# Sharing a one-hot table's columns among three engines, and adding the residual on VectorE, in two expert stages

## The diff under test

Of a group's 8 column tiles VectorE makes 3, GpSimd 3 (new) and ScalarE 2. `take` is computed first, straight from PSUM, and has a semaphore of its own; `put` follows, and only the first scatter waits for it on GpSimd. In the combination TensorE only transposes the weighted sum; VectorE adds the residual into a ring of 4 pieces of `up` (free by then), ScalarE squares from there, and the closing product reads it. ScalarE weighs 3 of 4 tiles where it weighed 2, VectorE 1 where it weighed 2.

```diff
@@ -1293,7 +1293,7 @@
         place, hi, lo = (s.sb(x, [P, 2 * NT]) for x in ("place", "hi", "lo"))
         row_hot = [s.sb(f"row_hot{v}", [P, 8, P]) for v in range(3)]
         col_hot = [s.sb(f"col_hot{v}", [P, 8, SLOTS]) for v in range(3)]
-        apart = s.sb("apart", [P, 6, SLOTS])
+        apart = s.sb("apart", [P, 4, SLOTS])
         neg_hi, neg_ticket = s.sb("neg_hi", [P, 2 * NT]), s.sb("neg_ticket", [P, 2 * NT])
         inv, pad, owner = (s.sb(x, [P, SLOTS]) for x in ("inv", "pad", "owner"))
         take, put = s.sb("take", [P, SLOTS], I32), s.sb("put", [P, SLOTS], I32)
@@ -1312,6 +1312,7 @@
         wide_ready, loaded, route, shifted, exp_ready, hot_ready, second_ready, count_mm, hi_ready, row_ready, apart_ready, col_ready = (
             s.sem(x) for x in ("wide_ready", "loaded", "route", "shifted", "exp_ready", "hot_ready", "second_ready",
                                "count_mm", "hi_ready", "row_ready", "apart_ready", "col_ready"))
+        pool_ready, taking, residual_ready = (s.sem(x) for x in ("pool_ready", "taking", "residual_ready"))
         inv_mm, table, taken, slot_begun, chosen = (s.sem(x) for x in ("inv_mm", "table", "taken", "slot_begun", "chosen"))
         tok_mm, tok_ready, summed, centered = (s.sem(x) for x in ("tok_mm", "tok_ready", "summed", "centered"))
         row_stored = [s.sem(f"row_stored{v}") for v in range(4)]
@@ -1328,6 +1329,9 @@
         n_loads = 2
         GROUPS = 2 * NT // 8
         parts3 = [range(j, min(j + 3, NT)) for j in range(0, NT, 3)]
+
+        def left(q):
+            return up[:, (q % 4) * CT:(q % 4 + 1) * CT]
 
         @block.sync
         def _(sp):
@@ -1357,7 +1361,16 @@
 
         @block.gpsimd
         def _(pool):
-            pool.wait_ge(table, 2)
+            pool.wait_ge(hi_ready, 2)
+            for g in range(GROUPS):
+                if g >= 3:
+                    pool.wait_ge(inv_mm, g - 2)
+                for n in range(3, 6):
+                    j = 8 * g + n
+                    h = pool.tensor_scalar(col_hot[g % 3][:, n, :], iota[:], hi[:, j:j + 1], ticket[:, j:j + 1],
+                                           ALU.is_equal, ALU.mult)
+                h.then_inc(pool_ready, 1)
+            pool.wait_ge(taking, 1)
             for v in range(4):
                 pool.wait_ge(row_stored[v], 16 * len(parts3[v::4]))
 
@@ -1369,6 +1382,8 @@
                     .then_inc(gathered[t % RING], 16)
 
             def scatter(t):
+                if t == 0:
+                    pool.wait_ge(table, 2)
                 pool.wait_ge(y_ready, t + 2)
                 pool.indirect_dma_start(yrows, bass.IndirectOffsetOnAxis(ap=put[:, t:t + 1], axis=0),
                                         yo[t % RING][:], None).then_inc(scattered[t % RING], 16)
@@ -1394,6 +1409,7 @@
             for g in range(GROUPS):
                 pe.wait_ge(row_ready, g + 1)
                 pe.wait_ge(col_ready, g + 1)
+                pe.wait_ge(pool_ready, g + 1)
                 for n in range(8):
                     r = pe.matmul(ps[1][:, 2, 0:SLOTS], row_hot[g % 3][:, n, :], col_hot[g % 3][:, n, :],
                                   start=(g == 0 and n == 0), stop=(g == GROUPS - 1 and n == 7))
@@ -1438,12 +1454,10 @@
 
             def gather_sum(q):
                 if q >= 4:
-                    pe.wait_ge(closed, q - 3)
+                    pe.wait_ge(residual_ready, q - 3)
                 pe.wait_ge(mixed, q + 1)
                 for a in range(4):
-                    xc = ps[q // 2 % 2][:, q % 2, a * P:(a + 1) * P]
-                    pe.matmul(xc, k["center"][:], xres[:, q * CT + a * P:q * CT + (a + 1) * P], start=True, stop=False)
-                    g = pe.matmul(xc, ya[q % 4][:, a, :], ident[:], start=False, stop=True)
+                    g = pe.transpose(ps[q // 2 % 2][:, q % 2, a * P:(a + 1) * P], ya[q % 4][:, a, :], ident[:])
                 g.then_inc(xc_mm, 1)
 
             def variance(q):
@@ -1490,15 +1504,15 @@
             for g in range(GROUPS):
                 if g >= 2:
                     act.wait_ge(col_ready, g - 1)
-                for n in range(3):
-                    j = 8 * g + 5 + n
-                    act.activation(apart[:, 3 * (g % 2) + n, :], iota[:], ACT.Square, bias=neg_hi[:, j:j + 1]).then_inc(apart_ready, 1)
+                for n in range(2):
+                    j = 8 * g + 6 + n
+                    act.activation(apart[:, 2 * (g % 2) + n, :], iota[:], ACT.Square, bias=neg_hi[:, j:j + 1]).then_inc(apart_ready, 1)
                 if g >= 3:
                     act.wait_ge(inv_mm, g - 2)
-                for n in range(3):
-                    j = 8 * g + 5 + n
-                    act.wait_ge(apart_ready, 3 * g + n + 1)
-                    h = act.activation(col_hot[g % 3][:, 5 + n, :], apart[:, 3 * (g % 2) + n, :], ACT.Relu,
+                for n in range(2):
+                    j = 8 * g + 6 + n
+                    act.wait_ge(apart_ready, 2 * g + n + 1)
+                    h = act.activation(col_hot[g % 3][:, 6 + n, :], apart[:, 2 * (g % 2) + n, :], ACT.Relu,
                                        bias=ticket[:, j:j + 1], scale=neg_ticket[:, j:j + 1])
                 h.then_inc(col_ready, 1)
             centre(20, len(parts))
@@ -1533,14 +1547,14 @@
             def weigh(q):
                 v = q % 4
                 act.wait_ge(y_loaded[v], 32 * (q // 4 + 1))
-                for a in range(2):
+                for a in range(3):
                     j = 4 * q + a
                     z = act.activation(ya[v][:, a, :], ya[v][:, a, :], ACT.Identity, scale=wt[:, 0, j:j + 1])
                 z.then_inc(weighed, 1)
 
             def square(q):
-                act.wait_ge(xc_mm, q + 1)
-                act.activation(sq[q % 3], ps[q // 2 % 2][:, q % 2, :], ACT.Square).then_inc(sq_ready, 1)
+                act.wait_ge(residual_ready, q + 1)
+                act.activation(sq[q % 3], left(q), ACT.Square).then_inc(sq_ready, 1)
 
             def rstd(q):
                 act.wait_ge(var_mm, q + 1)
@@ -1641,7 +1655,7 @@
                     dve.wait_ge(inv_mm, g - 2)
                 dve.tensor_tensor(row_hot[g % 3][:], iota8, lo[:, 8 * g:8 * g + 8]
                                   .rearrange("p (n o) -> p n o", o=1).to_broadcast([P, 8, P]), ALU.is_equal)
-                for n in range(5):
+                for n in range(3):
                     j = 8 * g + n
                     h = dve.tensor_scalar(col_hot[g % 3][:, n, :], iota[:], hi[:, j:j + 1], ticket[:, j:j + 1],
                                           ALU.is_equal, ALU.mult)
@@ -1653,13 +1667,14 @@
             dve.tensor_scalar(up_at[:], owner[:], float(UP), None, ALU.mult)
             dve.tensor_scalar(bias_at[:], owner[:], float(P), None, ALU.mult).then_inc(table, 1)
             dve.wait_ge(inv_mm, GROUPS)
-            then(dve.tensor_copy(inv[:], ps[1][:, 2, 0:SLOTS]))
+            found = ps[1][:, 2, 0:SLOTS]
+            then(dve.tensor_scalar(pad[:], found, T + 0.5, -float(T), ALU.is_gt, ALU.mult))
+            then(dve.tensor_tensor(pad[:], pad[:], found, ALU.add))
+            dve.tensor_scalar(take[:], pad[:], 1.0, 0.0, ALU.subtract, ALU.max).then_inc(taking, 1)
+            then(dve.tensor_copy(inv[:], found))
             then(dve.scalar_tensor_tensor(pad[:], inv[:], 0.5, dump[:], ALU.is_lt, ALU.mult))
             then(dve.tensor_tensor(pad[:], pad[:], inv[:], ALU.add))
-            then(dve.tensor_scalar(put[:], pad[:], 1.0, None, ALU.subtract))
-            then(dve.tensor_scalar(pad[:], inv[:], T + 0.5, -float(T), ALU.is_gt, ALU.mult))
-            then(dve.tensor_tensor(pad[:], pad[:], inv[:], ALU.add))
-            dve.tensor_scalar(take[:], pad[:], 1.0, 0.0, ALU.subtract, ALU.max).then_inc(table, 1)
+            dve.tensor_scalar(put[:], pad[:], 1.0, None, ALU.subtract).then_inc(table, 1)
             dve.wait_ge(exp_ready, 2)
             then(dve.tensor_reduce(small[:, 1, :], over_experts(pr), AX, ALU.add))
             then(dve.reciprocal(small[:, 2, :], small[:, 1, :]))
@@ -1706,7 +1721,7 @@
             def mix(q):
                 v = q % 4
                 dve.wait_ge(y_loaded[v], 32 * (q // 4 + 1))
-                for a in range(2, 4):
+                for a in range(3, 4):
                     j = 4 * q + a
                     z = dve.tensor_scalar(ya[v][:, a, :], ya[v][:, a, :], wt[:, 0, j:j + 1], None, ALU.mult)
                 z.then_inc(half_sum, 1)
@@ -1718,12 +1733,16 @@
                                                  ALU.mult, ALU.add)
                 z.then_inc(mixed, 1)
 
+            def residual(q):
+                dve.wait_ge(xc_mm, q + 1)
+                dve.tensor_tensor(left(q), xres[:, q * CT:(q + 1) * CT], ps[q // 2 % 2][:, q % 2, :], ALU.add) \
+                    .then_inc(residual_ready, 1)
+
             def close(q):
                 dve.wait_ge(rs_ready, q + 1)
-                dve.tensor_tensor(xres[:, q * CT:(q + 1) * CT], ps[q // 2 % 2][:, q % 2, :], rs[q % 3], ALU.mult) \
```

(6 more changed lines are left out.)

## The computation

```python
def _L1_ffn_ref(x, router_w, gate_proj, up_proj, down_proj):
    xf = x.reshape(-1, h)
    logits = xf @ router_w.T
    probs = jax.nn.softmax(logits, axis=-1)
    topk_p, topk_i = jax.lax.top_k(probs, K)
    routing_map = jax.nn.one_hot(topk_i, E, dtype=probs.dtype).sum(axis=1)
    if NORM_TOPK:
        probs = probs / topk_p.sum(-1, keepdims=True)
    weight = probs * routing_map
    g = jnp.einsum('th,ehf->tef', xf, gate_proj)
    u = jnp.einsum('th,ehf->tef', xf, up_proj)
    m = jax.nn.silu(g) * u
    out = jnp.einsum('tef,efh,te->th', m, down_proj, weight)
    return out.reshape(b, s, h)
...
    x = _layernorm(x + _L1_ffn_ref(x, L1_ffn_router_w, L1_ffn_gate_proj, L1_ffn_up_proj, L1_ffn_down_proj), axis=-1)
```

## The kernel as it stood

| what | value |
|---|---|
| median of 3 | 4698.27 us (4696.26 to 4699.99) |
| profiled execution | 4691.46 us, span 4689.1 us, granted clock 0.963 |
| PE, DVE, ACT, POOL busy | 4283.3, 3328.5, 3126.7, 1999.0 us |
| table groups, layer 1 / layer 2 | 1378.7 to 1420.7 us / up to 3041.3 us |
| first gather after the table, layer 1 | 1423.1 us |
| slots, layer 1 | 1423 to about 1780 us |
| combination, layer 1 | loads from 1779.7 us, last closing ends 1842.2 us |

### Its profile

How to read it: one execution, slowest core, us unless ns; L and a number is a source line. 1 busy time by engine, 2 the same in 40 slices (tenths; PEclk the granted TensorE clock), 3 DMA queues, 4 the chain that set the end, 5 groups by cost and what they waited for, 6 DMA issues and landing times. The chain is left out here.

```text
span 4689.1 us, 102271 instructions
## 1 busy us (share of the span) xinstructions
PE 4283.3 (91%) x37599; PEld 2827.0 (60%) x37599; DVE 3328.5 (71%) x5060; ACT 3126.7 (67%) x5723; POOL 1999.0 (43%) x2268
## 2 busy tenths in 40 slices
PE   8989888899979996999999998699979999999888
PEld 6767556556757774444444444566657667776665
DVE  6768777467764335999999995733369966666747
ACT  6878677467774335999999997833368844444356
POOL 4444255114416771555555550077724312212327
PEclk9999899899989998999999999899999999999999
DMA  3000000000021114000000001211130000000110
GB/s 105 3 2 3 2 1 1 1 6 10 3 62 43 53 52 118 1 1 1 1 1 1 1 1 54 81 49 52 52 92 3 3 1 2 1 2 2 58 57 37
DMA packets 123887, 118.84 MB, mean 25 GB/s; under 512 B 19600, under 2 KB 104080, under 8 KB 122640
## 3 DMA queue, kind: packets, MB, share of 16 engines
q1 hardware_dynamic: 106000, 76.62, 5.3%
q0 software_dynamic: 17408, 35.69, 2.5%
HBM read 81.84 MB, written 30.41 MB: 24 GB/s over the span
## 5 line engine op out<-in xcount | busy, mean ns | idle before, releaser
L1367 POOL DMA_INDIRECT L_ffn_xg<-L_ffn_xrows,L_ffn_take x272 | 263.2, 968 | 282.5 <-DVE L_ffn_take L1662 200.3
L2553 POOL TENSOR_TENSOR L_xattn_E<-L_xattn_E,L_xattn_rz 128x1024 f32<-128x1024 f32 x64 | 123.8, 1934 | 471.1 <-DVE L_xattn_rz L2773 471.1
L1373 POOL DMA_INDIRECT L_ffn_yrows<-L_ffn_yo,L_ffn_put x272 | 268.4, 987 | 100.9 <-issue 64.3
L1431 PEld LDWEIGHTS L_ffn_ps<-L_ffn_early_down,L_ffn_mT 128*128 128x128 f32 x1904 | 247.7, 191 | 105.0 <-issue 78.0
L2061 POOL TENSOR_TENSOR L_attn_dn<-L_attn_ex,L_attn_den 128x504 f32<-128x504 f32 x64 | 130.5, 2039 | 354.6 <-issue 264.6
L1411 PE MATMUL L_ffn_ps<-L_ffn_up,L_ffn_xT 128*128 x544 | 260.2, 560 | 17.4 <-DVE L_ffn_xT L1699 6.1
L1431 PE MATMUL L_ffn_ps<-L_ffn_early_down,L_ffn_mT 128*128 x1904 | 259.0, 276 | 2.6 <-DVE L_ffn_yo L1692 1.3
L1856 PE MATMUL L_attn_ps<-L_attn_mix,L_attn_wck 128*128 128x512 f32 x512 | 240.6, 592 | 0.0
L1521 ACT ACTIVATE L_ffn_mT<-L_ffn_ps 128x512 f32<-128x512 f32 x136 | 81.2, 597 | 236.5 <-PE L_ffn_ps L1420 236.5
L1871 PE MATMUL L_attn_ps<-L_attn_rl,L_attn_wcv 128*128 128x512 f32 x512 | 234.4, 600 | 0.0
L1681 DVE TENSOR_TENSOR L_ffn_m<-L_ffn_b,L_ffn_ps 128x512 f32<-128x512 f32 x136 | 93.6, 688 | 187.8 <-PE L_ffn_ps L1411 187.8
(11 more groups left out here) (626 smaller groups left out, 13509.7 us busy)
## 6 DMA issues: line engine op xcount, KB each, us to landing
L_ffn_row_hot<-L_ffn_yrows SPq DMA_DIRECT2D x32, 256.0 KB, 2.9
L_ffn_col_hot<-L_ffn_yrows SPq DMA_DIRECT2D x32, 256.0 KB, 3.3
L_ffn_w<-in_L_ffn_e_W SPq DMA_DIRECT2D x32, 256.0 KB, 4.5
L_ffn_xrows<-L_ffn_xtok SPq DMA_DIRECT2D x42, 192.0 KB, 2.1
L_ffn_xg<-L_ffn_xrows,L_ffn_take POOLq DMA_INDIRECT x272, 2.5
L_ffn_yrows<-L_ffn_yo,L_ffn_put POOLq DMA_INDIRECT x272, 2.3
main_x<-in_xT SPq DMA_DIRECT2D x8, 512.0 KB, 7.3
main_ctx<-in_ctxT SPq DMA_DIRECT2D x4, 1024.0 KB, 11.9
```

The lines of the kernel that those rows point to most:

```text
L1367: pool.indirect_dma_start(xg[t % RING][:], None, xrows, bass.IndirectOffsetOnAxis(ap=take[:, t:t + 1], axis=0)) \
L1373: pool.indirect_dma_start(yrows, bass.IndirectOffsetOnAxis(ap=put[:, t:t + 1], axis=0), yo[t % RING][:], None).then_inc(scattered[t % RING ...
L1431: g = pe.matmul(ps[1][:, 3, 0:P], mT[u][0:rows[a], a * P:(a + 1) * P], down[a][:, bass.ds(at, P)], start=(a == 0), stop=(a == FT - 1))
L2553: pool.tensor_tensor(E[u][:, j], E[u][:, j], rz[u][:, j].rearrange("p (a o) -> p a o", o=1).to_broadcast([P, 8, P]), ALU.mult).then_inc(no ...
```

## On the chip

Run time stayed within half a per cent, up by 0.49%.

The changed kernel takes 4722.5 us (median of 7, 4713.3 to 4726.3) against 4697.5 us before (median of 7, 4695.7 to 4702.8): 25 us more, ratio 1.0049, 95% interval 1.0037 to 1.0061. The profiled execution took 4726.3 us, with a span of 4723.6 us.

The account below looks back on a forecast made before the run. The fullest engine was to bound a table group at about 2.0 us instead of 2.43. Table 13, gather 2 and combination 1 us off 4698 gave 4682 us; with slip allowed, 4684 us, range 4671 to 4699.

Parts of the forecast that it names:

- GpSimd at 0.53 us a column, 1.6 us for three: Table: GpSimd's column of 136 elements priced from 1997 ns for 512 elements, 0.53 us each, 1.6 us for three.
- All four engines fit under about 2.0 us a group: Table: a group of eight columns falls from 2.43 us to under about 2.0 us, saving 0.43 us in 15 groups.
- the rival: Table: GpSimd and VectorE exclude each other on two-tensor operations, 2.7 us a group; slower had chance 0.13.
- The way to slower: Table: rows and GpSimd's columns add up, 9 us more over 32 groups; 4710 us with longer combination; chance 0.13.
- VectorE's and TensorE's share: Table: VectorE with three columns needs 1.93 us a group, as does TensorE without its wait.
- that a shorter table shortens the kernel: Table: the groups' saving comes off the kernel, 6.5 us a stage, 13 us in all.
- The earlier list for the gather, 1 us a stage: Gather: waits for three steps of 0.25 to 0.3 us instead of seven, saving 1 us a stage, 2 in all.
- The combination, 0 to -2 us for both stages: Combination: most turns 3.5 us, about 3.0 where closing comes first; 16 turns near today's 53 us, 0 to -2 us.

## Looking back

### Why the prediction was wrong

The prediction was 4684 us, between 4671 and 4699; 4722.5 us was measured, 25 us more than before instead of 14 less.

**The main cause.** A GpSimd column that began while VectorE ran the row comparison, 1.2 us long in every group and with two tensor operands in SBUF, stood until the comparison was over: all 24 columns that began so ended 0.79 us after it. With the eight that had begun less than 0.2 us ahead of the rows, one column in each of the 32 groups was caught, and took 1.51 to 2.19 us. GpSimd's three columns, 0.82 us each alone, averaged 1.15 us, so a group of the table took 3.44 us in place of 2.43 and the two tables 26.7 us more. Reading one of VectorE's two operands from PSUM, with all engines' shares as in the change, brought the columns back to a median of 0.81 us (at most 1.02) and the kernel from 4722.5 to 4694.8 us, where the kernel before took 4694.8 us in the same runs. Giving GpSimd a private copy of the common operand in SBUF changed nothing (4722.9 us). VectorE was hardly held in turn: in 24 groups the rows began 0.1 to 0.7 us into a column of 0.82 to 0.86 us, and took 1.22 to 1.23 us in 22 of them and 1.42 us in two. Why that is so, and what the two engines share when GpSimd stands, no run shows.

**"GpSimd at 0.53 us a column, 1.6 us for three": wrong.** This is the term that was mis-sized. It scaled 1997 ns for 512 elements down in proportion; at 136 elements an operation of the same name took 0.82 us. As an estimate from these two points, a column costs 0.4 us fixed and 3.1 ns an element. That alone would have removed the gain, since 3 x 0.82 = 2.46 us is the old group, but against before it cost nothing: the kernel in which only the row comparison read PSUM shows just this case, at 4694.8 us against 4694.8 before.

**"All four engines fit under about 2.0 us a group": the step that failed.** It took the fullest engine's own work as the bound, put the stall between VectorE and GpSimd at nothing and left it to the rival. GpSimd's own work was 2.46 us a group, and the stall added 0.98 us: 3.44 us.

**The way to slower: right in kind, too cheap.** The prediction named exclusion on two-tensor operations, after a 128x256 product that took 414 ns at its shortest and 1897 ns beside GpSimd, and priced it at 1.1 + 1.6 = 2.7 us a group, and 4710 us with a longer combination. With 0.82 us a column the same sum is 3.56 us; 3.44 was measured. Slower had a chance of 0.13, while that row showed such a stall in the kernel before: the median of 32 such products was over four times the shortest. The row gives the two times alone; what ran beside the long ones is in the timeline, and it is the other side of the stall. There VectorE was held behind GpSimd (trace before):

```profile
3507.76 1.89 POOL L332 TENSOR_TENSOR L_attn_Kbd<-L_attn_Kt,main_head_of_row 128x1024 f32<-128x1024 f32 x1
3508.04 1.90 DVE L632 TENSOR_TENSOR main_x<-L_attn_r,L_attn_rs 128x256 f32<-128x256 f32 x1
```

28 of the 32 products began 0.2 to 0.3 us into such a GpSimd multiplication and ended 0.28 us after it; the four that ran without one took 0.41 to 0.43 us.

**VectorE's and TensorE's share, and that a shorter table shortens the kernel: right.** TensorE's 1.93 us was the group's 2.43 less what its weight loads stood, 0.52 us a group in the trace before (at 1395.94 and 1398.38 us). With the stall removed (the row comparison reading PSUM), GpSimd at two columns and ScalarE at three, a group took 2.01 us, and the kernel 4681.5 us, 13.5 us less than before in the same runs. That is near the 14 us that had been forecast for the change itself.

**The earlier list for the gather, 1 us a stage: right in kind.** With the table's old split and the new order of the lists, the time from the first row comparison to the gather's list fell from 43.9 to 42.6 us.

**The combination, 0 to -2 us for both stages: right within what can be measured.** A turn with the residual ahead of the closing was put at 3.5 us with a stall of 0.7 to 1 us. Measured: 3.48 us from residual to residual (1851.99 to 1855.47), with a stall of 0.81 us. First load to last closing changed by +1.0 and -1.4 us in the two layers. With only the table's old split put back the kernel took 4693.6 us, ratio 1.0001 (0.9992 to 1.0011); with only the combination put back it kept its loss, 4719.1 us.

### What to carry to other kernels

Before GpSimd is given a share of VectorE's work, list what VectorE runs at the same time: a GpSimd operation that begins during one of VectorE's with two operands in SBUF may stand until that one ends, as the columns did here (1.51 to 1.90 us in place of 0.82), so count the sum of both times, or put one of VectorE's operands in PSUM, which cost the row comparison nothing here (1.22 us either way). Don't scale a GpSimd time down in proportion to its elements (here that gave 0.53 us where 0.82 was measured), and where a line's longest or median duration is several times its shortest, find what ran beside it before settling the chances.

### What the runs showed of the hardware

Who is held differs between the two places that the traces show. In the table it is GpSimd: VectorE's row comparison took 1.15 to 1.42 us in the changed kernel (1.22 to 1.27 before), GpSimd's columns 0.82 to 2.19 us. In the attention of the kernel before it is VectorE, whose product took 1.90 to 1.96 us behind a GpSimd multiplication of two tensors of 1.89 us, and 0.41 to 0.43 us without one. No run tells what makes the difference. VectorE's single-tensor column operations matter little: with the row comparison reading PSUM no GpSimd column took over 1.02 us.

Taking work off TensorE went with a lower clock. The combination stretches of the changed kernel and of before (us; busy of PE, PEld, DVE, ACT, POOL; granted clock; DMA share; GB/s), after first:

```profile
1796.00:1860.00 64.00, 32.64 (x96) 14.87 (x96) 42.35 (x112) 44.34 (x96) 0.00 (x0) 0.76 0.46 132
3440.00:3502.00 62.00, 26.80 (x96) 12.47 (x96) 42.41 (x112) 43.84 (x96) 0.00 (x0) 0.89 0.48 137
```

```profile
1779.00:1842.00 63.00, 46.63 (x288) 35.24 (x288) 35.53 (x112) 39.43 (x80) 0.00 (x0) 0.92 0.46 135
3404.00:3467.00 63.00, 46.85 (x288) 35.18 (x288) 35.80 (x112) 39.68 (x80) 0.00 (x0) 0.92 0.47 134
```

With a third of the matmuls (96 for 288) TensorE was idle for 49% of the stretch in layer 1 and 57% in layer 2, and in layer 1 it was granted 0.76 of full speed; from 1820 to 1827 us the granted clock was 0.52 (1.00 in the same window of the trace before), and a pair of averaging matmuls took 1.92 us where it took 1.02 later. The experiments bear this out. With the combination alone put back the granted clock was 0.92 in both layers, as before, and the stretch from first load to last closing 62.2 and 62.7 us (61.8 in both layers before). In the twelve such stretches with the new combination, over six kernels, the time follows the clock:

| granted clock | stretches | first load to last closing, us |
|---|---|---|
| 0.89 | 7 | 60.4 to 60.6 |
| 0.82 | 2 | 61.8, 62.0 |
| 0.79, 0.76, 0.70 | 3 | 62.6, 62.8, 63.4 |

So the new combination was 1.2 to 1.4 us a layer shorter than before (61.8) where the clock stayed at 0.89, and lost that again where it fell further. What decides which of the two happens is not shown.
